# Retention block with 64-row matmuls for scores and state products, and compact queries

### What does this kernel compute?

```python
def step(S, inp):                      # one chunk of C rows, all 16 heads
    qi, ki, vi = inp                   # keys and queries 64 wide, values 128
    o_inter = jnp.einsum('bhcd,bhde->bhce', qi * dq[None, :, :, None], S)
    A = jnp.einsum('bhid,bhjd->bhij', qi, ki) * Dmat[None]
    o_intra = jnp.einsum('bhij,bhje->bhie', A, vi)
    S = gC[None, :, None, None] * S + jnp.einsum('bhjd,bhje->bhde', ki * dkv[None, :, :, None], vi)
    return (S, o_inter + o_intra)
...
rms = o * jax.lax.rsqrt(jnp.mean(o * o, axis=-1, keepdims=True) + 1e-05) * g_norm_w
o = rms * (g * jax.nn.sigmoid(g))
return o.reshape(b, t, H * DV) @ Wo
...
x = x + _layernorm(_L0_attn_ref(_layernorm(x, axis=-1), ...), axis=-1)
x = x + _layernorm(_L0_ffn_ref(_layernorm(x, axis=-1), ...), axis=-1)
```

### What does the change do?

Queries are stored once (QT, 1024 columns, one copy instead of two) without zeros. Scores become sixteen matmuls of 64 rows and 128 columns, in two calls per block instead of four: the even head of a pair uses partitions 0 to 63 and writes bank 3, the odd one partitions 64 to 127 and bank 4, alternately. The state products become sixteen 64-row matmuls in two calls of their own, ahead of the masked products that are added to them. A group of four heads is now four even or four odd ones, and the gate's copy and the rows of WO follow that order. The calls move to other slots.

```diff
@@ -124,7 +124,7 @@
     OSQ = OO[:, 2048:4096]
     FFO = OO.bitcast(F32)
     XS = psb("XS", (128, D))
-    QBD = psb("QBD", (128, 2048), BF16)
+    QT = psb("QT", (128, 1024), BF16)
     KT = psb("KT", (128, 1024), BF16)
     GS = psb("GS", (128, 2048), BF16)
     ABM = psb("ABM", (128, 2 * 512), BF16)
@@ -232,6 +232,9 @@
         if c < 32:
             return (c % 4) // 2 * 8192 + c // 4 * 1024 + (c % 2) * 512
         return c * 512
+
+    def head(g, j):
+        return 8 * (g // 2) + 2 * j + g % 2
 
     W1F = WBIG[:, 0:16384].bitcast(F8)
     W2F = WBIG[:, 16384:32768].bitcast(F8)
@@ -471,49 +474,53 @@
                               start=(c == 0), stop=(c == 7))
             mm.then_inc(t_pj, 1)
 
-        def scores(b, g):
-            if g == 0:
+        def scores(b, gg):
+            if gg == 0:
                 t.wait_ge(a_tb, tbo[("k", b)])
-            if g < 2:
                 if b >= 1:
-                    t.wait_ge(v_s, 2 * (b - 1) + g + 1)
+                    t.wait_ge(v_s, 2 * b)
             else:
-                t.wait_ge(v_mk, 4 * b + g - 1)
-            for pp in range(2):
-                p = 2 * g + pp
-                mm = t.matmul(bank(3 + g % 2)[:, pp * 256:(pp + 1) * 256],
-                              KT[:, p * 128:(p + 1) * 128],
-                              QBD[:, p * 256:(p + 1) * 256],
-                              start=True, stop=True)
-            mm.then_inc(t_sc, 1)
-
-        def outs(b, g):
-            t.wait_ge(v_mk, 4 * b + g + 1)
-            if g == 0:
-                t.wait_ge(a_pj, pj_n[(b, 7)] + 1)
+                t.wait_ge(v_mk, 4 * b + 2)
+            for j in range(4):
+                p = 4 * gg + j
+                for r in (0, 1):
+                    mm = t.matmul(bank(3 + r)[:, j * 128:(j + 1) * 128],
+                                  KT[64 * r:64 * r + 64, p * 128:(p + 1) * 128],
+                                  QT[64 * r:64 * r + 64, p * 128:(p + 1) * 128],
+                                  start=True, stop=True)
+                    if j == 3:
+                        mm.then_inc(t_sc, 1)
+
+        def state_outs(b, gg):
+            if gg == 0:
                 if b >= 1:
                     t.wait_ge(a_st, b)
-            if g < 2:
                 if b >= 2:
                     t.wait_ge(a_ln2, b - 1)
                 elif b == 1:
                     t.wait_ge(a_o, 4)
             else:
-                t.wait_ge(a_o, 4 * b + g - 1)
-            for hh in range(4):
-                h = 4 * g + hh
-                p = h // 2
-                t.matmul(bank(5 + g % 2)[:, hh * 128:(hh + 1) * 128],
-                         ABM[:, (g % 2) * 512 + hh * 128:
-                             (g % 2) * 512 + (hh + 1) * 128],
-                         VT[:, (b % 2) * 2048 + h * 128:
-                            (b % 2) * 2048 + (h + 1) * 128],
-                         start=True, stop=False)
-                mm = t.matmul(bank(5 + g % 2)[:, hh * 128:(hh + 1) * 128],
-                              QBD[:, p * 256 + (h % 2) * 128:
-                                  p * 256 + (h % 2 + 1) * 128],
-                              SBB[:, p * 128:(p + 1) * 128],
-                              start=False, stop=True)
+                t.wait_ge(a_o, 4 * b + 2)
+            for j in range(4):
+                p = 4 * gg + j
+                for r in (0, 1):
+                    t.matmul(bank(5 + r)[:, j * 128:(j + 1) * 128],
+                             QT[64 * r:64 * r + 64, p * 128:(p + 1) * 128],
+                             SBB[64 * r:64 * r + 64, p * 128:(p + 1) * 128],
+                             start=(j == 0), stop=False)
+
+        def outs(b, g):
+            t.wait_ge(v_mk, 4 * b + g + 1)
+            if g == 0:
+                t.wait_ge(a_pj, pj_n[(b, 7)] + 1)
+            for j in range(4):
+                h = head(g, j)
+                mm = t.matmul(bank(5 + g % 2)[:, j * 128:(j + 1) * 128],
+                              ABM[:, (g % 2) * 512 + j * 128:
+                                  (g % 2) * 512 + (j + 1) * 128],
+                              VT[:, (b % 2) * 2048 + h * 128:
+                                 (b % 2) * 2048 + (h + 1) * 128],
+                              start=False, stop=(j == 3))
             mm.then_inc(t_o, 1)
 
         def kv(b, k):
@@ -553,8 +560,8 @@
             for c in range(4 * k, 4 * k + 4):
                 for hf in range(2):
                     mm = t.matmul(bank(5 + hf), OGT[:, c * 128:(c + 1) * 128],
-                                  WO[:, c * 1024 + hf * 512:
-                                     c * 1024 + (hf + 1) * 512],
+                                  WO[:, head(c // 4, c % 4) * 1024 + hf * 512:
+                                     head(c // 4, c % 4) * 1024 + (hf + 1) * 512],
                                   start=(c == 0), stop=(c == 15))
             if k == 3:
                 mm.then_inc(t_wo, 1)
@@ -581,16 +588,15 @@
                     t.wait_ge(a_xq, 1)
                 transp("g0", i - 1, OT[:, 0:1024])
             slot(i, 1)
-            if at:
-                scores(i, 1)
             if wb:
                 if i == NB - 1:
                     t.wait_ge(a_xq, 2)
                 transp("g1", i - 1, OT[:, 1024:2048])
             slot(i, 2)
             if at:
+                state_outs(i, 0)
                 outs(i, 0)
-                scores(i, 2)
+                outs(i, 1)
                 if i in IS:
                     t.wait_ge(v_ws, IS.index(i) + 1)
                     t.wait_ge(a_tb, tbo[("s", i)] - 1)
@@ -598,13 +604,13 @@
                              start=True, stop=True).then_inc(t_tb, 1)
             slot(i, 3)
             if at:
-                outs(i, 1)
-                scores(i, 3)
+                scores(i, 1)
             slot(i, 4)
             if at:
-                outs(i, 2)
+                state_outs(i, 1)
             slot(i, 5)
             if at:
+                outs(i, 2)
                 outs(i, 3)
             slot(i, 6)
             if at:
@@ -664,8 +670,12 @@
             else:
                 if gi == 8 and b >= 1:
                     s.wait_ge(v_og1, b)
-                s.activation(GS[:, (gi - 8) * 512:(gi - 7) * 512], src,
-                             AF.Silu).then_inc(a_pj, 1)
+                m = gi - 8
+                s.activation(
+                    GS[:].rearrange("p (g r j d) -> p g r j d", g=2, r=2,
+                                    j=4)[:, m // 2, :, 2 * (m % 2):2 * (m % 2) + 2, :],
+                    src.rearrange("p (j r d) -> p r j d", j=2, r=2),
+                    AF.Silu).then_inc(a_pj, 1)
 
         def oev(b, g):
             s.wait_ge(t_o, 4 * b + g + 1)
@@ -724,17 +734,15 @@
             slot(i, 2)
             if at:
                 oev(i, 0)
+                oev(i, 1)
                 if i in IS:
                     tev("s", i, WSUM[:, 64:65])
+            slot(i, 3)
             prep(i, 0)
-            slot(i, 3)
-            if at:
-                oev(i, 1)
             slot(i, 4)
+            slot(i, 5)
             if at:
                 oev(i, 2)
-            slot(i, 5)
-            if at:
                 oev(i, 3)
             prep(i, 1)
             slot(i, 6)
@@ -766,11 +774,7 @@
                 s.wait_ge(t_tb, tbo[("q", b)])
                 if b >= 1:
                     s.wait_ge(t_o, 4 * b)
-                qv = QBD[:].rearrange("p (h n) -> p h n", n=256)
-                tv = TB.rearrange("p (h n) -> p h n", n=128)
-                s.activation(qv[0:64, :, 0:128], tv[0:64, :, :], AF.Identity)
-                s.activation(qv[64:128, :, 128:256], tv[64:128, :, :],
-                             AF.Identity).then_inc(a_tb, 1)
+                s.activation(QT[:], TB, AF.Identity).then_inc(a_tb, 1)
             slot(i, 9)
             prep(i, 2)
             if at:
@@ -805,7 +809,6 @@
 
     def vector_program(v):
         v.memset(NEGH[:], -0.5)
-        v.memset(QBD[:], 0.0)
         v.memset(SST[:], 0.0)
         v.memset(SBB[:], 0.0).then_inc(v_zr, 1)
         v.memset(ONESF[:], 1.0).then_inc(v_init, 1)
@@ -893,8 +896,6 @@
                 v.wait_ge(d_tq, 32 * (b + 1))
                 v.drain()
                 rope_a()
-            if at:
-                mask(i, 2)
             slot(i, 1)
             if pj:
                 if b >= 1:
@@ -902,6 +903,7 @@
                 rope_b(QR[:]).then_inc(v_qr, 1)
             slot(i, 2)
             if at:
+                mask(i, 2)
                 mask(i, 3)
             slot(i, 3)
             if ln:
```

### What does the profiler show before the change?

How to read it: one execution, slowest core, us unless ns; L and a number is a source line. 1 busy time by engine, 2 the same in 40 slices (tenths; PEclk the granted TensorE clock), 3 DMA queues, 4 the chain that set the end, 5 groups by cost and what they waited for, 6 DMA issues and landing times.

```text
span 2173.3 us, 37900 instructions; the slowest of 8 cores (2160.3 to 2173.3 us)
## 1 busy us (share of the span) xinstructions
PE 2031.3 (93%) x11906; PEld 1038.2 (48%) x11906; DVE 1660.0 (76%) x2409; ACT 1307.4 (60%) x1886; POOL 413.4 (19%) x592
## 2 busy tenths in 40 slices
PE   1899999999999999999997889999999999999996
PEld 0355555444445555555553334545454544455553
DVE  1267777888888898898977687778777878777763
ACT  0467877767676666666656675555665565655440
POOL 1123223232323233233231000000000000000101
PEclk8999999999999999999998899999999999999997
DMA  9954655565664534544462311111212121111211
GB/s 175 179 126 149 185 156 172 176 200 192 190 197 129 159 122 139 155 137 144 129 203 63 120 50 40 42 47 49 49 49 49 44 50 44 44 40 40 48 51 41
DMA packets 88194, 237.61 MB, mean 109 GB/s; under 512 B 9387, under 2 KB 17963, under 8 KB 87615
## 3 DMA queue, kind: packets, MB, share of 16 engines
q1 hardware_dynamic: 70447, 184.86, 25.5%
q0 software_dynamic: 17552, 50.34, 13.9%
HBM read 201.60 MB, written 50.34 MB: 116 GB/s over the span
## 4 chain that ended last, share of the span: by engine, by line
PE 76%; DVE 6%; DMA 5%; issue 5%; ACT 4%; DVEq 2%; POOL 1%; SPq 0%; ACTq 0%; POOLq 0%
PE PS L467 24%; PE PS L1226 19%; PE PS L1208 18%; PE PS L555 8%; PE PS L540 3%; DMA WBIG<-wv 2%; PE PS L506 1%; DMA WST<-w2t 1%; PE PS L512 1%; PE PS L484 1%; DMA XS<-x 1%; PE PS L524 1%; ACT R L1255 1%; PE PS L1175 1%; DVE R L832 1%
## 5 line engine op out<-in xcount | busy, mean ns | idle before, releaser
L467 PE MATMUL PS<-WBIG,R 128*128 128x512 bf16 x3072 | 726.8, 382 | 31.3 <-DMA WBIG<-wv 25.0
L1226 PE MATMUL PS<-WBIG 128*128 128x512 fp8e4 (+2 forms) x2112 | 498.8, 380 | 11.0 <-DVE WBIG L1340 11.0
L467 PEld LDWEIGHTS PS<-WBIG,R 128*128 128x128 bf16 x3072 | 293.0, 98 | 334.9 <-issue 42.2
L1255 ACT ACTIVATE R<-PS,CWB 128x510 f32<-128x510 f32 (+2 forms) x288 | 209.3, 727 | 217.2 <-PE PS L1208 217.2
L1310 DVE SCALAR_TENSOR_TENSOR R<-PS,CWB,R 128x510 f32<-128x510 f32 (+2 forms) x288 | 197.8, 687 | 184.8 <-ACT R L1255 184.5
L1226 PEld LDWEIGHTS PS<-WBIG 128*128 128x128 bf16 (+2 forms) x2112 | 224.5, 107 | 236.9 <-issue 19.8
L1208 PE MATMUL PS<-R,WBIG 128*128 128x512 bf16 (+1 forms) x1280 | 277.7, 362 | 3.1 <-DVE R L1334 2.8
L555 PE MATMUL PS<-WBIG,OGT 128*128 128x512 bf16 x1024 | 242.5, 380 | 0.3 <-ACT OO L677 0.2
L1208 PE MATMUL PS<-WST,WBIG 128*128 128x512 bf16 (+1 forms) x1024 | 218.7, 357 | 5.1 <-DVE R L1334 5.0
L1334 DVE SCALAR_TENSOR_TENSOR R<-PS,CWB,R 128x510 f32<-128x510 f32 (+2 forms) x288 | 198.5, 689 | 17.8 <-DVE R L1310 0.9
L1267 ACT ACTIVATE WBIG<-R 128x510 bf16<-128x510 f32 (+2 forms) x288 | 165.6, 575 | 44.8 <-DVE R L1334 43.7
(11 more groups left out here) (128 smaller groups left out, 2774.8 us busy)
## 6 DMA issues: line engine op xcount, KB each, us to landing
WST<-w1t SPq DMA_DIRECT2D x64, 512.0 KB, 5.9
WST<-w2t SPq DMA_DIRECT2D x64, 512.0 KB, 5.1
R<-x SPq DMA_DIRECT2D x32, 512.0 KB, 8.5
XS<-x POOLq DMA_DIRECT2D x32, 512.0 KB, 8.7
x1s<-XS SPq DMA_DIRECT2D x32, 512.0 KB, 3.8
OO<-x1s POOLq DMA_DIRECT2D x24, 512.0 KB, 5.3
y<-OO SPq DMA_DIRECT2D x24, 512.0 KB
R<-cq SPq DMA_DIRECT2D x32, 256.0 KB, 3.0
```

Source lines behind the costliest of these rows:

```text
L467: mm = t.matmul(bank(n % 3), XT[:, (b % 2) * D + c * 128: (b % 2) * D + (c + 1) * 128], W[:, c * wm + off:c * wm + off + 512], start=(c == ...
L1226: mm = t.matmul(obank(o)[0:m, hf * 512:(hf + 1) * 512], ych(w, c, 128 * j, 128 * j + m), W2F[:, c * 1024 + hf * 512: c * 1024 + (hf + 1) * ...
L1255: s.activation(A0[:, (st % 3) * 512:(st % 3) * 512 + n], hbank(st)[:, 1:n + 1], AF.Identity, scale=CW[:, k * 3 + 1:k * 3 + 2], bias=CB[:, ...
```

### How long did it take before?

| | before |
|---|---|
| median time | 2179.58 us |
| time of the profiled execution | 2174.9 us |
| span of its slowest core | 2173.3 us |
| PE busy | 2031.3 us, 93% |
| DVE busy | 1660.0 us, 76% |
| ACT busy | 1307.4 us, 60% |
| granted PE clock, all cores | 0.98 |

### Did it help?

The edit hardly moved the run time (+0.45%).

The changed kernel takes 2191.47 us, the median of 8 runs (2186.43 to 2451.61), against 2179.24 us for the kernel before on the same chip. The ratio is 1.0045, with a 95% interval of 1.0031 to 1.0059: slower by 0.45%, some 9.8 us. (The ratio leaves out three executions in which one half of the chip ran at a lower clock, which the median of 2191.47 us includes; the five others took 2186.43 to 2192.39 us.) The profiled execution took 2186.98 us, its slowest core 2185.4 us.

What follows compares the result with a forecast made beforehand. TensorE was taken to set the pace in the 32 retention blocks. Its matmul terms cancelled, 1.76 us against 1.76 us per block, and 5 us won off that path gave 2175 us, range 2155 to 2208.

Steps and rivals of the forecast that it cites:

- Nothing won on TensorE, half being lost on changing the array's shape: Scores and state products on TensorE, per block: four calls of 0.44 us take 1.76 us, replacing 1.76 us.
- 64-row matmuls in the two halves do not run side by side: 2208 us: Strongest rival, in the new TensorE calls: each takes 0.22 us more, 28 us over 32 blocks; no chance of its own.
- ScalarE copies the queries once, and most of 9.0 us of waiting may go: ScalarE's copy for the next projection comes sooner, so most of the transposes' 9.0 us wait may go; 5 us counted won.
- Against it, the evacuation of both last groups must end before the output projection: Behind slot 5: both last output groups come there and must be evacuated before the output projection; no size given.

### Why was the prediction wrong?

The prediction was 2175 us, slightly faster, with a range of 2155 to 2208 us. The kernel became slower: 2191.47 us against 2179.24 as medians of all runs, and by 0.45%, some 9.8 us, as the ratio. The range held the time, the direction was wrong.

**The main cause.** ScalarE evacuates each output group from a PSUM bank, and the output projection overwrites these banks, so it must wait for the last evacuation. Before the change one group was computed and evacuated behind the projection of slot 5, and ScalarE was done 0.78 us before the output projection started. After it both last groups are evacuated there, one after the other: ScalarE can start only when the projection of slot 5 is done, and then works for 2.56 us instead of 1.58. TensorE has no more to do meanwhile than before (0.44 to 0.45 us behind slot 5), since the third group came there without its state products: these stand behind slot 4. The 0.98 us more on ScalarE, less the 0.78 us to spare, and 0.14 us for the handing over (935.84 to 935.98) are 0.34 us, and for so long TensorE is held in a steady block (the trace shows 0.28 us of it as idle time), and the idle time before the squares adds up to 9.2 us between blocks 2 and 31 (mean of the cores; 0.2 us before). With the third group alone put back behind slot 4 the wait fell to 0.9 us and the ratio to the kernel before to 0.9994. With one call of state products alone put behind slot 5 the ratio was 1.0008. The old matmuls with all calls in the new places, state products still inside their groups, took 0.9999, and with the state products split off too 1.0044, as slow as the change, 1.0045. So it takes both, the groups moved together and the state products left out of the move, and the wait comes with either form of the matmuls.

**"Nothing won on TensorE, half being lost on changing the array's shape."** Nearly right. A call of eight 64-row matmuls was predicted at 0.44 us from the 64-column calls of the state update, and measured 0.42 us. Four such calls take 1.68 us per block against the 1.76 us of what they replace. A steady block without the wait took 33.4 us (third group back) against 33.5 us before: some 0.1 us won per block, or about 3 us over the 32 blocks as an estimate, where the sum had nothing. The Trainium skill, "TensorEngine Tiling (Array Packing)", section "Key Properties", says that a change of tiling mode drains TensorE and that tiles work independently. The trace fits both: the two matmuls of a pair start 3 to 4 ns apart and the next pair 0.05 to 0.07 us later, so of the 0.42 us about 0.22 is streaming of four pairs, and the other 0.20 is spent on entering and leaving. That a drain is what these 0.20 us are is not shown.

**"64-row matmuls in the two halves do not run side by side: 2208 us"**, the way named as the strongest to the other side. It did not happen: the starts above show them side by side, and eight of them start and end within 0.40 us, as eight 64-column ones do within 0.41. The slower time came on another way.

**"ScalarE copies the queries once, and most of 9.0 us of waiting may go."** Over-counted. ScalarE's busy time fell by 33.7 us, but the transposes' wait for that kind of copy, between blocks 2 and 31, went only from 6.9 to 6.3 us (mean of the cores). It vanished in blocks 2 to 8 (1.2 to 0 us), went from 5.0 to 4.7 us in blocks 8 to 16, and rose from 0.7 to 1.6 us behind them. So these 5 us were not won, and this term failed too.

**"Against it, the evacuation of both last groups must end before the output projection."** This is the step that failed. The place was named, and it is where the time went, but it got no price in the sum. The trace of the kernel before had one. There TensorE goes on from the projection of slot 5 at 921.95 (920.22 plus 1.73 us), ScalarE starts on it at 922.20, and needs 0.50 us for it, 0.48 us for each of four output evacuations and 0.14 us for the end of the last, 2.81 us after TensorE went on. TensorE has masked products (0.44 us), a projection (1.73) and the state update (0.44) in that time, 2.61 us. That is an estimate of at least 0.2 us of waiting in each of 31 blocks, 6 us, and this alone turns 5 us won into a loss. The runs showed 0.34 us per block, since another 0.14 us pass from ScalarE's end to TensorE's start (935.84 to 935.98), in all some 10.5 us. The Trainium skill, "TensorEngine Tiling (Array Packing)", section "PSUM Bottleneck", warns that tiling speeds up TensorE but not the evacuation; the trace agrees as to the evacuations, which keep their 0.60 us, though here TensorE was not faster: ScalarE's run beside it had become longer.

**What stays open.** Over blocks 16 to 31 the account nearly closes: the stretch takes 504.9 us before, 501.8 with the third group back and 507.3 after, so 3.1 us are won, 1.1 of them in idle time of TensorE, and 5.5 lost, of which 15 times 0.34 us are 5.1. With the wait taken out the kernel should then be faster than the one before, and it is only level with it. Part is given back behind block 31, where the rest took 1028.7 us before, 1032.1 us after, 1031.0 us with the new places alone and 1032.4 us with the third group back. There TensorE waits 1.9 us after the change for a copy for the feed-forward layer that ScalarE now makes behind the evacuations of the last block's first two groups instead of between them, against 0.3 us before, and 1.0 us for the last block's squares, against none (means of the cores). With the third group back these two are 1.3 and 0.2 us, which does not explain its 1032.4 us, and no run isolates the copy. Blocks 8 to 16 took 286.4 to 290.6 us in the kernels of this study against 283.9 us before, in one execution each. Of the 6.7 us that the change adds there, the trace shows 2.8 us as waits for squares and 1.8 us as longer waits for the copies of the gated outputs; the cause of the latter is not shown.

### What carries over to other kernels?

When calls are regrouped around a saturated engine, add up on both sides of each bank: what the evacuating engine must do from its last release to the next writer, and what the saturated engine has to do meanwhile. Moving work to an earlier place on the saturated engine is not neutral even where its total is unchanged; it can take away the cover of somebody else's evacuation, as the ratios of 0.9999 and 1.0044 without and with the state products split off show. Matmuls on half of the array pay in short calls only if the entering and leaving, here 0.2 us per call, is less than what running two by two wins.

### What did the runs show of the hardware?

Eight 64-row, 128-column matmuls, alternating between the two halves and two banks, cost 0.42 us with entering and leaving, and eight whole-array ones of 128 columns 0.45 us (two output groups' masked products, 933.02 to 933.47). So eight are about the size of call at which packing by halves breaks even in this kernel; longer calls might save more, which no run here tried. Not expected was how regular the loss is: 0.28 to 0.32 us of idle time in nearly every steady block, mean of the cores, from engines whose busy shares, 93% and 58%, tell nothing of it.
